# The image's own term of a feed-forward output as a diagonal product in PSUM, evacuated by ScalarE

### What is the reference?

```python
x = x + _L0_conv_ref(_gn(x), w_off, b_off, w_conv, b_conv)
x = x + _L1_conv_ref(_gn(x), gamma, beta, w1, b1, w2, b2)

# L0: the image, sampled bilinearly at offsets from a 3x3 convolution, then a 3x3 convolution
off = conv2d(x, w_off, b_off, stride=1, pad=1)
off = off.reshape(n, 2, K * K, h, w).mean(axis=2)
...
warped = grid_sample_bilinear(x, gx, gy)
return conv2d(warped, w_conv, b_conv, stride=STRIDE, pad=K // 2)

# L1: a weighted sum of the pixel's k most similar neighbours (k = 1, the pixel itself, nearly
# everywhere), a group norm with gain, and a feed-forward
enhanced = output + nx
h = jnp.einsum('bchw,oc->bohw', enhanced, w1) + b1[None, :, None, None]
h = jax.nn.relu(h)
ffn = jnp.einsum('bchw,oc->bohw', h, w2) + b2[None, :, None, None]
return enhanced + ffn
```

### What was edited?

For bands 0 to 25, PE adds the image times a diagonal matrix (the channel's scale on the diagonal) to the same PSUM bank, and ACT evacuates each chunk with the bias. DVE's `output` and ACT's `own_term` stay for the tail. The diagonal is made once for a pair by DVE.

```diff
+        own_gain = sb("own_gain", [P, 2, C])
...
+            def whole_output(i, k):
+
+                q = i // BANDS
+                act.wait_ge(norm_b, q + 1)
+                act.wait_ge(f_ps, AHEAD + 2 * i + k + 1)
+                stored, count = y_stored(i)
+                act.wait_ge(stored, AHEAD + 16 * count)
+                nc.scalar.activation(y_of(i)[:, k * CPX:(k + 1) * CPX], ps[:, FFN, 0:CPX], ACT.Identity,
+                                     bias=svs[:, q % 2, 24:25]).then_inc(y_ok, 1)
+
...
                 for i in a[0:1]:
                     tokens(i)
                 for m in sums_bands(s):
+                    whole_output(m, 0)
                     pixel_sums(m, 1)
...
                 if n is not None:
                     to_ring(n)
+                for m in sums_bands(s):
+                    whole_output(m, 1)
...
-                for i in ffn_bands(s + 1):
-                    own_term(i)
+                if s == LAST - 1:
+                    own_term(TAIL)
...
                 link(nc.vector.tensor_scalar(sv[:, 23:24], sv[:, 15:16], 1.0, None, ALU.add))
+                if q < PAIRS - 1:
+                    for im in range(2):
+                        a = slice(im * C, (im + 1) * C)
+                        link(nc.vector.tensor_scalar(own_gain[a, q % 2, :], const("ident")[a, a], sv[a, 23:24], None, ALU.mult))
...
-                v.wait_ge(e_ok, AHEAD + i + 1)
+                v.wait_ge(e_ok, AHEAD + i - TAIL + 1)
...
-                for m in ffn_bands(s):
-                    output(m, 0)
...
-                for m in ffn_bands(s):
-                    output(m, 1)
...
                 pe.wait_ge(h_sb, AHEAD + 2 * i + k + 1)
                 take(FFN)
+                q, b = divmod(i, BANDS)
                 for im in range(2):
-                    ins = nc.tensor.matmul(ps[im * C:(im + 1) * C, FFN, 0:CPX], w2_lhs[:, :], hid[:, k, im, :], start=True, stop=True)
+                    ins = nc.tensor.matmul(ps[im * C:(im + 1) * C, FFN, 0:CPX], w2_lhs[:, :], hid[:, k, im, :], start=True, stop=i >= TAIL)
+                if i < TAIL:
+                    pe.wait_ge(norm_b, q + 1)
+                    for im in range(2):
+                        a = slice(im * C, (im + 1) * C)
+                        ins = nc.tensor.matmul(ps[a, FFN, 0:CPX], own_gain[a, q % 2, :], chunk_of(xb[q], b, k)[a, :], start=False, stop=True)
                 ins.then_inc(f_ps, 1)
```

### What did one profiled run look like?

The page is one execution under the profiler, slowest core; times in us unless marked ns, Lnnn a source line. Parts: engine busy times, 40 slices in busy tenths (PEclk is TensorE's granted clock), DMA queues, the critical chain, the costliest instruction groups (busy, mean ns, idle before and its releaser), DMA issues. The chain is left out here.

```text
span 1168.6 us, 16703 instructions
## 1 busy us (share of the span) xinstructions
PE 728.5 (62%) x5683; PEld 427.1 (37%) x5683; DVE 740.8 (63%) x1679; ACT 432.9 (37%) x734; POOL 434.3 (37%) x413
## 2 busy tenths in 40 slices
PE   0530456667668867867766765676666776457633
PEld 0420234434345443534433433434323452223313
DVE  4132645676467995856776865697767886775523
ACT  0420222212213553633453442443434375365420
POOL 4006335667665754644463434443636000000000
PEclk9965678778766987977887877677868797667655
DMA  5693465445474453353363332212423001001100
GB/s 161 130 227 108 101 206 121 120 103 133 106 238 118 128 135 103 105 137 96 96 162 87 90 91 82 81 57 62 118 59 107 22 17 39 26 17 32 50 25 3
DMA packets 178107, 113.92 MB, mean 97 GB/s; under 512 B 157157, under 2 KB 157557, under 8 KB 178021
## 3 DMA queue, kind: packets, MB, share of 16 engines
q1 hardware_dynamic: 157670, 60.32, 20.1%
q0 software_dynamic: 19200, 52.45, 15.8%
q10 hardware_dynamic: 1152, 0.07, 0.1%
HBM read 67.45 MB, written 40.80 MB: 93 GB/s over the span
## 5 line engine op out<-in xcount | busy, mean ns | idle before, releaser
L635 POOL DMA_INDIRECT gat<-table,idx_i x400 | 421.2, 1053 | 469.3 <-DVE wsplit L1082 284.8
L1643 PE MATMUL ps<-wring,conv_lhs 128*64 128x320 f16 (+1 forms) x2880 | 297.4, 352 | 63.7 <-issue 59.8
L1643 PEld LDWEIGHTS ps<-wring,conv_lhs 128*64 128x64 f16 x2880 | 192.6, 127 | 176.6 <-issue 129.0
L739 ACT ACTIVATE hid<-ps,b_gain 128x320 f32<-128x320 f32 x160 | 75.1, 523 | 256.2 <-issue 195.3
L1066 DVE TENSOR_TENSOR gat<-gat,wgt 128x1280 f32<-128x1280 f32 x80 | 119.2, 1490 | 5.9 <-DMA gat<-table,idx_i 3.0
L682 ACT ACTIVATE wsplit<-gat 128x640 f16<-128x640 f32 x40 | 29.4, 735 | 229.1 <-DVE gat L1074 211.4
L1657 PE MATMUL ps<-x_all,w_gain 64*128 64x320 f32 x320 | 84.2, 598 | 7.4 <-DVE agg L1373 3.4
L1676 PE MATMUL ps<-d_band,cst 128*32 128x320 f32 x108 | 50.4, 556 | 53.0 <-DVE kmap_px L1215 15.1
L1666 PE MATMUL ps<-hid,w_lhs 128*64 128x320 f32 x320 | 71.0, 526 | 13.4 <-DVE e_band L1180 8.1
L1016 DVE TENSOR_TENSOR zband<-ps,zband 64x640 f16<-64x640 f32 x40 | 33.2, 830 | 70.0 <-ACT zband L674 63.8
L1026 DVE SCALAR_TENSOR_TENSOR pos<-ps,cst 128x10 f32<-128x10 f32 x80 | 9.7, 164 | 106.6 <-remote 98.5
(11 more groups left out here) (331 smaller groups left out, 1158.4 us busy)
## 6 DMA issues: line engine op xcount, KB each, us to landing
table<-tok SPq DMA_DIRECT2D x160, 160.0 KB
x_all<-x SPq DMA_DIRECT2D x16, 800.0 KB, 8.2
y<-e_band SPq DMA_DIRECT2D x34, 320.0 KB
gat<-table,idx_i POOLq DMA_INDIRECT x400
x_all<-zband SPq DMA_DIRECT2D x60, 35.0 KB
zmoved<-zband SPq DMA_DIRECT2D x60, 35.0 KB
y<-wring SPq DMA_DIRECT2D x6, 320.0 KB, 2.2
sums<-m_band SPq DMA_DIRECT2D x99, 5.0 KB
```

The source lines that it names most:

```text
L635: pool.indirect_dma_start(gat[:, u, t, im, :], None, tables[q][:, :], bass.IndirectOffsetOnAxis(ap=idx_i[:, b * TILES + t, im:im + 1], axi ...
L739: ins = nc.scalar.activation(hid[:, k, im, :], ps[:, hidden_bank(i, k) + im, 0:CPX], ACT.Relu, bias=b1_gain[:, q % 2, im:im + 1])
L1643: ins = nc.tensor.matmul(ps[im * C:(im + 1) * C, CONV + k, lo * W:hi * W], conv_lhs[:, a, t, :], wring[:, im, first - 1 + dy + lo:first - ...
```

### How long did it take before?

| | before |
|---|---|
| median of 3 runs | 1178.19 us (1165.08 to 1179.72) |
| the profiled execution | 1170.47 us, span 1168.6 us |
| PE busy | 728.5 us (62%) |
| PE weight loads | 427.1 us (37%) |
| DVE busy | 740.8 us (63%) |
| ACT busy | 432.9 us (37%) |
| POOL busy | 434.3 us (37%) |
| mean granted clock of TensorE | 0.747 |

### Did it help?

The kernel now needs 2.2% more time.

| | before | after |
|---|---|---|
| median of 10 runs | 1170.77 us (1165.08 to 1179.72) | 1199.74 us (1187.75 to 1206.59) |
| ratio, 95% interval | 1 | 1.0219 (1.0175 to 1.0263) |
| span of the profiled execution | 1168.6 us | 1198.4 us |
| mean granted clock | 0.747 | 0.758 |

The change makes the kernel slower: by 29.0 us in the medians, and by 2.2%, some 26 us, in the ratio. Whether the loss is over 2% is not settled, as the interval begins at 1.0175. A median is of all runs, while a ratio compares only the fast runs of the two kernels, so the two sizes differ.

A forecast was written before the change was run, and what follows sets the result against it. The prediction took TensorE to set the pace in about 17 of 26 changed slots: +13 us there, -9 us in the other 9, +1 us for diagonals, 1 or 2 us back, sum +3 us: 1181 us, from 1159 to 1199.

The forecast's parts named there:

- TensorE's added time: In slots 14 to 39, the added diagonal products cost TensorE about 0.8 us a slot, 20 us in all.
- the 17 slots: Those of slots 14 to 39 where TensorE was taken as later; its 0.8 us counted in each, +13 us.
- TensorE sets the pace in most slots: In most of slots 14 to 39 TensorE is the later engine, so VectorE's gain falls into its wait.
- VectorE's relief pays in the other nine slots, -9 us: In 9 of slots 14 to 39, the two additions dropped from VectorE save 1.0 us each, -9 us.
- ScalarE breaks even: In slots 14 to 39, ScalarE drops a 0.909 us pass and gains two evacuations, taken at 0.432 us each.
- A late second chunk: In every changed slot, ScalarE's place in the order delays the second chunk by another half microsecond.
- The bank freed earlier gives back 1 or 2 us: At the offsets: ScalarE's evacuation frees the FFN bank a little earlier, giving back 1 or 2 us.
- The clock falls with the added work: Over the kernel, the added work lowers the clock; part of the slower case of 1212 us.
- my strongest way to a slower end: TensorE sets all 26 slots, second chunk late, clock lower: 26 x 1.3 us, 1212 us; slower by over 2%: chance 0.13.

### Where the prediction held and where it failed

**The outcome and its main cause.** The change lost 29.0 us in the medians (1199.74 against 1170.77 us); the ratio is 1.0219, with an interval from 1.0175 to 1.0263. I had forecast almost no change, +3 us, and 1181 us, from 1159 to 1199. The median lies 0.7 us above that range, well within its noise, but the change in time was missed by 26 us. That the time came so near the range is luck in part: I had added to 1178.19 us, the median of three runs of the kernel before, and its median of ten runs is 7.4 us lower. The main cause is the time that the diagonal products add on TensorE, which can't be hidden in much of these slots. Taken out of the change, they gave back 19.2 us (1180.51 us, and a ratio to the kernel before of 1.0041, from 0.9996 to 1.0085). Put twice into the kernel before, they cost 45.6 us (ratio 1.0372, from 1.0279 to 1.0464). Put into it once, they cost 19.6 us (1192.22 against 1172.61 us), in four runs that scatter from 1176.57 to 1200.70 us.

**The step that failed: TensorE's added time was sized at half.** I halved the 162 records of the second product once and called the result 81 pairs, so 0.39 us a pair, 0.8 us a slot, 20 us in all. But one call on 32-bit data is shown as two records, and one chunk takes a pair of calls, one an image. So 162 records are 81 calls, or 40 pairs: 31.7 us for 40.5 chunks is 0.78 us. The new product measured 0.79 us a chunk, 1.6 us a slot, 41.0 us in all 26 slots. With 1.6 us in the 17 slots in which I took TensorE to be the later engine, the term would have been +27 us, not +13 us.

**TensorE sets the pace in most slots: right in kind.** The reading was that VectorE waits for the convolution (28.0 us in 15 of 20 slots) and TensorE hardly for VectorE. The share was about half, not two thirds: with 40.0 us added to TensorE by the products alone, the changed slots became 19.9 us longer. It isn't a fixed share. With the products twice, another 26.0 us of TensorE made them another 25.1 us longer (580.5 and 605.6 us).

**VectorE's relief pays in the other nine slots, -9 us: wrong.** With its addition cut to 4 of 320 pixels and nothing else changed, the kernel took 1172.44 us, 1.0058 of before (1.0011 to 1.0105). The relief itself was smaller than the 25 us I had counted: in the change VectorE's busy time fell by 16.2 us. That TensorE doesn't pace a slot doesn't mean that VectorE's additions do. In the slots with work on the count maps, VectorE stands idle for 5 to 11 us at a time, for TensorE, for ScalarE, or for a releaser that the profile doesn't name. That the time of the two additions ends in those waits is my reading of the trace; no run isolates it.

**ScalarE breaks even: nearly.** An evacuation with bias took 0.526 us where I had used 0.432 us, the row of a plain copy of 96 partitions. Two of them less the dropped 0.909 us is +0.14 us a slot; the total moved from 432.9 to 433.8 us. A late second chunk, which I had feared, doesn't show either: no engine's idle time ends with an evacuation.

**The bank freed earlier gives back 1 or 2 us: not shown.** The 1.8 us for which the offsets waited for VectorE's addition are gone, but the kernel with the new evacuation and without the products took 1.0041 of before (0.9996 to 1.0085), no gain.

**The clock falls with the added work: it didn't.** This was part of my strongest way to a slower end. The mean granted clock, as a share of 2.4 GHz, was 0.747 before, 0.758 after, and 0.768 with the products twice.

What stays open: by the medians, the 29.0 us are some 19 us of products and some 10 us of the rest; by the ratios, the 26 us are some 21 us of products and some 5 us of the rest. The kernel with the new evacuation and without the products (1.0041) and the one with VectorE's addition cut (1.0058) both lie slightly above 1. So part of the rest may be how a shifted order falls in with the stretches in which TensorE issues slowly. No run isolates that, and the lower ends of the two intervals, 0.9996 and 1.0011, leave little or nothing of it.

### What carries over to other kernels?

Before a row is turned into a price, count its records against the calls in the code: records a call, calls a chunk, chunks a slot. An addition on VectorE of 0.49 us and a 32-bit product on TensorE of 0.79 us are a bad exchange where VectorE waits for TensorE, and "the other engine is later only in some slots" doesn't make the relieved engine the pace of the rest. A quick test for who sets the pace is to double the added work and to cut the relieved work, each alone, with enough runs: here four runs of one kernel scattered by 24 us.

### What did the runs show of the hardware?

- A 32-bit product with 4 columns isn't nearly free: with the diagonal products cut to 4 columns, a pair of calls took 0.28 us a chunk against 0.79 us with 320 columns. Its records took 162 ns at the least and 217 ns in the median. The Trainium skill, "TensorE: Matmul & The Clock Gate", section "Single matmul latency", gives the latency of one bf16 matmul on the full array at the upper clock as (398 + N) / 2.4 ns; for N = 4 that is an estimate of 168 ns. The offsets' 128x128 products of 4 columns in 16 bits agree with it (mean of 167 ns), and so does the shortest of the 32-bit records; their median lies above it.
- Two 64x64 products in different quadrants and one 128x128 product, both of 320 columns in 32 bits, kept TensorE busy for nearly the same time, 0.79 and 0.83 us a chunk. The pair's four records, of 473 ns each in the mean, fit into 0.79 us, so they overlap.
- A pair of diagonal products pushed the next operation by 0.69 us, but a second pair right behind it added 0.54 us of busy time. So the price of a short group depends on what stands around it; why, no run here isolates.
- In every kernel TensorE had stretches of 2 to 10 us in which calls started 0.6 to 1.4 us apart and waited for nothing that the profile shows. Within the changed slots this idle time was 59.3 us before and 45.5 us after at the offsets, and 28.1 and 33.4 us at the convolution. The added calls didn't raise the sum. What the stretches are, no run here shows.
